# Turning the attention result for the feed-forward product one projection earlier between rows of a one-core transformer layer

### Which function is being tuned?

```python
h = W[x] + (lora_B @ lora_A[:, x]) * 2                 # embedding with a rank 8 addition
y = layernorm(h)
q, k = tanh(y W_Q) * pi/4, tanh(y W_K) * pi/4          # one number per head, 16 heads
V = y W_V                                              # 16 heads of 64
cos_KV, sin_KV = cumsum(cos(k) * V), cumsum(sin(k) * V)   # along the row
cos_K, sin_K = cumsum(cos(k)), cumsum(sin(k))
heads = (cos(q) * cos_KV + sin(q) * sin_KV) / (cos(q) * cos_K + sin(q) * sin_K + 1e-6)
h = h + heads W_O
h = h + layernorm(h) (W_ff + up_aux lora_up lora_down down_aux)^T + b
```

### Which lines change?

The order of the instructions on three engines changes, for the six rows of the middle; no instruction is added, taken away or changed. On TensorE the first turning for the feed-forward of row b-1 goes from before `qkv(nxt, 5)` to before `qkv(nxt, 4)`. On ScalarE its `y_hi` goes from behind the copy of third 4 to ahead of it. On VectorE `y_lo` of the first turning goes ahead of `mask(b, 3, 1)` and of the first statistics, and `y_lo` of the second goes ahead of the second statistics.

```diff
@@ rows_by_two, TensorE
                             if i == 1:
                                 do_turn_y(0, nxt, 1)
-                            if i == 5:
+                            if i == 4:
                                 do_turn_y(1, prev, 0)
                             if i == 6:
                                 do_turn_y(1, prev, 1)
@@ run, ScalarE
                     y_hi(0, y1_hi, nxt, 1)
-                    for n in range(1, 5):
+                    for n in range(1, 4):
                         v_copy(nxt, n)
                     y_hi(1, y2_hi, prev, 0)
+                    v_copy(nxt, 4)
                     v_copy(nxt, 5)
                     y_hi(1, y2_hi, prev, 1)
@@ run, VectorE
                     mask(b, 3, 0)
+                    lo(1, 0)
+                    mask(b, 3, 1)
                     stats(1, 0)
-                    mask(b, 3, 1)
-                    lo(1, 0)
                     mask(b, 3, 2)
+                    lo(1, 1)
                     stats(1, 1)
-                    lo(1, 1)
                     mask(b, 3, 3)
```

### What did one profiled run look like?

One profiled execution on the slowest core, in us unless ns is written; L12 is line 12 of the kernel. 1 busy time (PEld: TensorE's weight loads), 2 busy tenths in 40 slices (PEclk: granted clock), 3 DMA queues, 4 the chain that ended last, 5 costly groups with the idle time before them and its releaser, 6 DMA issues.

```text
span 390.4 us, 8643 instructions
## 1 busy us (share of the span) xinstructions
PE 375.7 (96%) x3311; PEld 342.4 (88%) x3311; DVE 287.2 (74%) x579; ACT 194.7 (50%) x376; POOL 84.1 (22%) x134
## 2 busy tenths in 40 slices
PE   7999999998999989999999999999999999999996
PEld 5687888998989989899899989899898998988995
DVE  5888866898558965789558994689757895489674
ACT  4568465645445545545456355365455454663210
POOL 5601310004400072002800035000620014001322
PEclk9999999999999999999999999999999999999999
DMA  6600010001010021000210001100210000100011
GB/s 211 209 3 2 16 43 2 0 2 32 27 55 0 2 59 55 0 2 2 55 55 2 2 19 38 55 0 2 57 46 10 2 0 2 55 0 2 2 55 55
DMA packets 8273, 12.04 MB, mean 31 GB/s; under 512 B 1050, under 2 KB 6960, under 8 KB 8240
## 3 DMA queue, kind: packets, MB, share of 16 engines
q1 hardware_dynamic: 6288, 5.94, 4.6%
q0 software_dynamic: 1536, 4.33, 4.0%
q10 hardware_dynamic: 416, 1.28, 0.9%
HBM read 7.36 MB, written 4.19 MB: 30 GB/s over the span
## 4 chain that ended last, share of the span: by engine, by line
PE 80%; DVE 10%; ACT 4%; issue 3%; DMA 1%; POOL 0%; DVEq 0%; ACTq 0%; POOLq 0%
PE ps L402 74%; DVE wts L1121 3%; PE ps L474 3%; DVE y_lo L1058 2%; DVE ln L1046 2%; PE ps L437 2%; DMA wts<-in_wqkv 1%; ACT k_group L820 1%; ACT q_group L820 1%; DVE ln_mv L1051 1%; ACT wo_hi L820 0%; ACT st_hi L820 0%; DVE st L1022 0%; ACT y_hi L820 0%; PE ps L442 0%
## 5 line engine op out<-in xcount | busy, mean ns | idle before, releaser
L1121 DVE TENSOR_TENSOR wts<-ps,cst 128x512 f32<-128x512 f32 x128 | 86.2, 687 | 28.6 <-PE ps L402 27.4
L402 PE MATMUL ps<-wo_hi,at_hi 128*128 128x256 f32 x256 | 73.5, 287 | 0.0
L402 PE MATMUL ps<-wo_lo,at_hi 128*128 128x256 f32 x256 | 72.2, 282 | 0.0
L402 PE MATMUL ps<-wo_hi,at_lo 128*128 128x256 f32 x256 | 71.8, 281 | 0.0
L354 POOL TENSOR_TENSOR ln_ve<-ln_mv,cst 128x2 f32<-128x2 f32 (+1 forms) x33 | 6.6, 199 | 288.3 <-DVE ln_mv L1051 268.5
L402 PE MATMUL ps<-wqkv_hi,y_hi 128*128 128x352 f32 x192 | 64.8, 338 | 0.8 <-DVE y_lo L1058 0.8
L402 PE MATMUL ps<-wqkv_lo,y_hi 128*128 128x352 f32 x192 | 61.9, 322 | 0.0
L402 PE MATMUL ps<-wqkv_hi,y_lo 128*128 128x352 f32 x192 | 61.7, 322 | 0.0
L402 PE MATMUL ps<-wts,V 128*64 128x128 f32 x1024 | 60.4, 275 | 0.0
L402 PEld LDWEIGHTS ps<-wts,V 128*64 128x64 f32 x1024 | 55.5, 137 | 2.9 <-issue 0.2
L820 ACT ACTIVATE at_hi<-ps 128x512 fp32r<-128x512 f32 x64 | 38.0, 598 | 39.2 <-PE ps L402 39.2
(11 more groups left out here) (96 smaller groups left out, 601.9 us busy)
## 6 DMA issues: line engine op xcount, KB each, us to landing
out_h<-outb SPq DMA_DIRECT2D x7, 512.0 KB, 2.8
wts<-in_wqkv ACTq DMA_DIRECT2D x1, 1056.0 KB, 5.6
outb<-in_wo SPq DMA_DIRECT2D x1, 1024.0 KB, 8.4
emb<-in_table,idx_cur POOLq DMA_INDIRECT x28, 2.8
raw_ff<-in_wff SPq DMA_DIRECT2D x1, 256.0 KB, 3.0
out_h<-outb SPq DMA_DIRECT2D x1, 256.0 KB, 2.1
out_h<-outb SPq DMA_DIRECT2D x2, 128.0 KB, 1.7
cst<-in_consts ACTq DMA_DIRECT2D x1, 198.5 KB, 2.7
```

The lines of the kernel that those rows point to most:

```text
L402: return nc.tensor.matmul(*args, skip_group_check=True, **kw)
L1121: tt(wts[:, c % 2, g * HG:(g + 1) * HG, :], scores_ps(b, n), causal.unsqueeze(1).to_broadcast([P, HG, P]), ALU.mult).then_inc(s_wts, 1)
```

### How fast was the old version?

| | |
|---|---|
| time, median of 3 runs | 392.89 us (392.3 to 393.43) |
| profiled execution, time | 392.26 us |
| its span | 390.4 us |
| TensorE matmul busy | 375.7 us, 96% |
| VectorE busy | 287.2 us, 74% |
| ScalarE busy | 194.7 us, 50% |
| GpSimd busy | 84.1 us, 22% |
| TensorE's share of the chain that ended last | 80% |
| granted TensorE clock, mean | 0.999 |

### What happened to the run time?

The kernel now needs 1.8% less time.

The kernel after takes 385.79 us (median of 4 runs, 385.68 to 385.95) against 392.77 us of the kernel before in its 4 runs (392.3 to 393.43). The ratio is 0.9821, with a 95% interval of 0.9804 to 0.9838: faster by 1.8%, or 7.0 us. The profiled executions took 385.68 us (span 383.8 us) and 392.26 us (span 390.4 us), so the two traces differ by 6.6 us. The prediction had the direction, but its 387.8 us and its range of 386.9 to 390.3 us lie above the measured time.

What follows compares the result with a forecast made beforehand. The prediction took TensorE, busy for 96% of the span, to bound the kernel. 392.9 - 5.3 = 387.6 us, with 0.2 us allowed for waits coming back, gave 387.8 us, range 386.9 to 390.3 us (8 times in 10).

Steps and rivals of the forecast that it cites:

- the wait would vanish: Before the second feed-forward turning, TensorE's wait for the first y_lo, 5.3 us in total, disappears in all six middle rows.
- the term of 5.3 us: TensorE's six listed waits before the second turning, 5.3 us in total, taken off 392.9 us to give 387.6 us.
- little would come back: Before the feed-forward product, the second y_lo ends at 187.8, TensorE arrives at 188.0; 0.2 us allowed in all.
- The way to a slower kernel: Later second statistics delay GpSimd and add_ffn, TensorE stalls 1.3 us a row: 395.3 us; slower by over 0.3%, chance 0.04.
- the start of the sum: The whole kernel's time before the change, 392.9 us, from which the forecast subtracted 5.3 us.

### Why the direction and the mechanism were right, and the time was 2 us too high

**The main cause of the gain.** The kernel after is 7.0 us faster (385.79 against 392.77 us) because TensorE no longer waits, in each of six middle rows, for VectorE to free the shared PSUM bank before the second turning. From the start of the scores ahead of it to the start of the projection behind it that stretch took 10.13 us over six rows before and 3.48 us after: 6.65 us. The spans differ by 6.6 us (390.4 and 383.8 us); over the middle rows and the last one together the gain is 6.4 us, mainly because 0.15 us came back in a new small wait, and 0.15 us were gained ahead of them, which nothing ties to the change.

**That the wait would vanish: right.** It was forecast that the first turning would start 1.2 us sooner, and its `y_lo` end 0.7 us before TensorE wants the bank. In the trace after, the turning is 1.19 us nearer to the scores ahead of it, and `y_lo` ends at 182.49 us for a turning at 183.24 us, 0.75 us before (0.52 us before its weight load, which starts at 183.01 us). It takes both halves of the change. With the turning earlier but VectorE's order put back the kernel took 392.48 us (ratio to before 1.0002), as `y_lo` then stands behind 1.8 us of masks and statistics although its input is there. With VectorE's order alone it took 391.74 us (0.998), as VectorE is ready and its input isn't.

**The step that failed: the term of 5.3 us, "392.9 - 5.3 = 387.6 us".** The prediction took the idle time that the trace lists before the turning as what the waits cost. From start to start they cost 6.65 us. In a stream without waits the instruction behind the scores starts 0.24 us after they start, while they are listed for 0.40 us, so the first 0.16 us of a delay falls into that overlap and is listed as nothing. Behind the wait the stream refills: the turning is listed at 0.66 us instead of 0.60, and the next projection starts 0.41 us after it instead of 0.35 or 0.36. Together it is a little over 0.22 us a wait, 1.35 us for six. Part of the restart may be the weight load: it starts 0.23 us ahead of a turning that doesn't wait (183.01 and 183.24 us), and together with one that does (186.66 and 186.67 us). No run takes the parts of the 0.22 us separately. With `y_lo` of the first turning one mask later the kernel had six waits of 0.2 us before the second turning: 1.1 us of idle was listed, its span grew by 2.4 us and its time was 388.11 us, where listed idle would have given 386.9 us. The Trainium skill, "Perfetto Trace Analysis", section "Tensor Engine Instruction (MATMUL, LD_WEIGHTS)", says that the end of a TensorE instruction in the profile is estimated and not observed, and "TensorE: Matmul & The Clock Gate", section "Step-by-step: what each phase is for", that the drain of one product overlaps the fill of the next. The rows here agree with the second: 0.40 us listed, 0.24 us to the next start.

**That little would come back: right, by a thin margin.** The next wait in line was the one for the second `y_lo` before the feed-forward product. It was forecast that this `y_lo` would end 0.2 us before TensorE wants it, and 0.2 us were allowed for losses. The trace after shows 0.25 us in the row compared, but to the start of the product; its weight load starts 0.16 us sooner (185.43 and 185.59 us), so 0.09 us were left. In the first of the six rows `y_lo` was late for the weight load, and 0.15 us came back without any idle listed before the product. The margin hangs on the order of VectorE: with the second `y_lo` behind its statistics again the wait moved there and the kernel took 391.11 us, 5.3 us more than the kernel after.

**The way to a slower kernel: its delay came, its cost did not.** It was that later statistics would make GpSimd, and with it VectorE's `add_ffn`, late enough to stall TensorE. VectorE's waits for GpSimd did grow, from 8.0 to 13.9 us. But `add_ffn` ends at 191.70 us and TensorE's second feed-forward product starts at 192.89 us with no idle listed before it, so this stayed off the path.

**What is left.** Of the 2.0 us between the forecast of 387.8 and the measured 385.79 us, 1.35 us is the mis-sized term. Another 0.5 us is most likely the start of the sum: 392.9 us was the median of 3 runs between 392.3 and 393.43 us, and 20 later runs of the same kernel had a median of 392.42 us, which would make the gain 6.6 us, as the two traces have it, and not 7.0 us. The kernel after was not timed again beside them, so this is not shown. The remaining 0.2 us is too small to be placed. The range began at 386.9 us, only 0.7 us under the 387.6 us, and so left no room for an error of 1.35 us in its main term.

### What carries over to other kernels?

A wait of an engine whose instructions overlap costs its delay from start to start, not the idle time listed before it: take two starts around the wait, and subtract the same stretch from a place where nothing waits. Short waits are undercounted the most in proportion, and one of 0.15 us was not listed for the product at all. On TensorE, look at when the weight load would start, as it is held by the wait too. And when a buffer goes from engine to engine in a chain (turn, high part, low part, next turn), look at every link in its own engine's order, and at the next user of the same buffer as well. Here VectorE's order alone brought 0.7 us, the other two engines' alone nothing, and all but the second `y_lo` 1.3 us (391.11 against 392.42 us). The new place of ScalarE's copy was not tried by itself.

### What did the runs show of the hardware?

- A wait of TensorE in this stream cost more than its listed idle, by an amount that differed by place and hardly by length. Before the turning it was 0.21 to 0.23 us, for waits of 0.2 us and of 0.8 to 1.05 us: 0.16 us of overlap with the instruction ahead, and some 0.06 us in which the instructions behind it are slower to start. Before the first feed-forward product it was 0.26 to 0.27 us, for waits of 0.28 us and of 0.5 to 0.84 us, with 0.10 us in the start of the product behind it. The Trainium skill, "TensorE: Matmul & The Clock Gate", section "Single matmul latency", states a constant of about 166 ns at the full clock for one bf16 product by itself; the 0.16 us of overlap is the same size, though it is taken from a listed end, which is an estimate.
- TensorE's wait for `y_lo` held the weight load too. Without a wait the load starts 0.16 us ahead of the feed-forward product (185.43 and 185.59 us), with one both start together (96.00 and 96.01 us).
- The granted clock stayed at 1.0 of full speed (2.4 GHz) in the kernel after as it did before (0.999), so none of the gain is clock.
